# Later split and beta work on GpSimd in the third stage, an earlier output norm and a shorter filler in the fifth, in a two-layer vision tower

## What was changed

Four tables and three counts change. In window 2 the high parts of attention weights 2 and 3 go from tiles 9 and 11 to 12 and 14, their low parts from 10 and 12 to 14 and 15. In windows 0 to 2 the four beta additions go from tiles 9, 10, 11, 12 to 12, 13, 13, 14; in window 3 they stay. In window 4 the centring goes from tiles 8, 8, 9, 9 to 7, 7, 8, 8, the last step of the output norm from 10, 11, 11, 12 to 9, 9, 10, 10, and the split of the last weight group from tile 13 to 12. Three `keep_busy` calls get fewer products: 8 to 2 in window 4; 5 to 4 in window 3 and 5 to 2 in window 4; 6 to 4 in window 3.

```diff
+    YLAST = plan(ystats=(5, 5, 6, 6), ymoments=6, centred=(7, 7, 8, 8), yadded=(9, 9, 10, 10))
+    BETA = [(12, 13, 13, 14)] * (NC - 1) + [(9, 10, 11, 12)]
...
-    SPLIT = {(0, 11): 0, (3, 12): 1, (3, 14): 2, (4, 2): 3, (4, 4): 4, (4, 6): 5, (4, 8): 6, (4, 10): 7, (4, 13): 8}
+    SPLIT = {(0, 11): 0, (3, 12): 1, (3, 14): 2, (4, 2): 3, (4, 4): 4, (4, 6): 5, (4, 8): 6, (4, 10): 7, (4, 12): 8}
-    AT_HIGH, AT_LOW = {3: 0, 4: 1, 9: 2, 11: 3}, {4: 0, 5: 1, 10: 2, 12: 3}
+    AT_HIGH, AT_LOW = {3: 0, 4: 1, 12: 2, 14: 3}, {4: 0, 5: 1, 14: 2, 15: 3}
...
-                    if w < NC and 9 <= t < 9 + NP:
-                        beta_added(w, t - 9)
+                    for p in range(NP):
+                        if w < NC and t == BETA[w][p]:
+                            beta_added(w, p)
...
-                        out_norm(t, w - 1, YPLAN)
+                        out_norm(t, w - 1, YLAST if w == NC else YPLAN)
...
                         if m == 1:
-                            keep_busy(8)
+                            keep_busy(2)
                         x_main_pe(pe, n_att(m + 1), m)
...
                         if m < 2:
-                            keep_busy(5)
+                            keep_busy(4 - 2 * m)
                         logits(m, m % 2)
...
                         if m == 0:
-                            keep_busy(6)
+                            keep_busy(4)
                         gates_pe(pe, M1, m, MC, gx1)
```

## What the kernel has to compute

```python
h = tok(x)                                   # patches @ W_proj + b, class token, + pos
h = h + attn0(ln(h))                         # 12 heads of 16, scores in a 64-wide latent space
h = h + ffn0(ln(h))
h = h + attn1(ln(h))
h = h + ffn1(ln(h))

def ffn0(x):                                 # 8 experts of width 256, top 2
    sparse = top2_normalised(softmax(gelu(x @ w1 + b1) @ w2 + b2))
    moe = sum_e sparse[e] * (gelu(x @ down_w[e] + down_b[e]) @ up_w[e])
    return layer_norm(x + moe) * gamma + beta

def attn1(x):                                # token statistics instead of a score matrix
    w = heads(x @ w_qkv)
    Pi = softmax(sum(normed(w)**2, -1) * temp)
    dots = sum_n (Pi / (sum(Pi) + 1e-8)) * w * w
    return (-(w * Pi) / (1 + dots)) @ w_out + b_out

def ffn1(x):                                 # 8 experts of width 192, top 2, plus a shared one of 768
    routed = sum_e gate[e] * ((silu(x @ w_gate[e]) * (x @ w_up[e])) @ w_down[e])
    shared = (silu(x @ ws_gate) * (x @ ws_up)) @ ws_down
    alpha = sigmoid(x @ sg_w + sg_b)
    return alpha * shared + (1 - alpha) * routed
```

## The kernel as it stood

| | |
|---|---|
| time, median of 3 | 514.41 us (514.04 to 515.44) |
| profiled execution | 515.08 us, span 513.3 us |
| TensorE matmul busy | 459.4 us (90%) |
| VectorE busy | 340.4 us (66%) |
| ScalarE busy | 274.2 us (53%) |
| GpSimd busy | 258.7 us (50%) |
| mean granted clock | 0.994 |
| 192 to 240 us (third window and its edges) | TensorE 38.4 of 48, VectorE 35.9, GpSimd 27.0 |
| 290 to 350 us (most of the fifth window) | TensorE 53.9 of 60, VectorE 51.9, GpSimd 50.7 |

### Its profile

The page is one execution under the profiler, slowest core; times in us unless marked ns, Lnnn a source line. Parts: engine busy times, 40 slices in busy tenths (PEclk is TensorE's granted clock), DMA queues, the critical chain, the costliest instruction groups (busy, mean ns, idle before and its releaser), DMA issues.

```text
span 513.3 us, 11125 instructions
## 1 busy us (share of the span) xinstructions
PE 459.4 (90%) x4050; PEld 436.9 (85%) x4050; DVE 340.4 (66%) x1055; ACT 274.2 (53%) x626; POOL 258.7 (50%) x318
## 2 busy tenths in 40 slices
PE   2989988899999998778989799998999999999992
PEld 2978977788998998777878798897999899899992
DVE  4546557646576746797866799788866787665541
ACT  4344546664667366755558756574357534533330
POOL 0655733545345423955557698865535362433341
PEclk9999999999999999999999999999999999999997
DMA  8900010400110024002005253021100030003000
GB/s 299 419 24 0 3 42 3 153 1 1 57 41 1 2 59 147 1 3 74 22 1 172 90 144 103 2 58 60 50 18 1 6 105 19 3 6 102 20 2 18
DMA packets 22071, 29.90 MB, mean 58 GB/s; under 512 B 7404, under 2 KB 17460, under 8 KB 21504
## 3 DMA queue, kind: packets, MB, share of 16 engines
q1 hardware_dynamic: 22016, 29.19, 17.4%
HBM read 28.18 MB, written 0.99 MB: 57 GB/s over the span
## 4 chain that ended last, share of the span: by engine, by line
PE 48%; DVE 21%; ACT 9%; issue 8%; POOL 5%; DMA 1%; DVEq 0%; POOLq 0%; SPq 0%; ACTq 0%
PE banks L222 21%; DVE z_raw L1745 3%; ACT xn L287 3%; PE banks L664 3%; PE banks L640 2%; PE banks L1972 2%; PE banks L1968 2%; PE banks L1973 2%; PE banks L1970 2%; PE banks L1969 2%; DVE score_max_recip L550 2%; PE banks L2086 2%; POOL z L1123 1%; DVE stats L264 1%; DVE ctx_low L1609 1%
## 5 line engine op out<-in xcount | busy, mean ns | idle before, releaser
L1123 POOL TENSOR_TENSOR z<-z_raw,zh 128x296 fp32r<-128x296 f32 x136 | 114.3, 842 | 178.6 <-ACT zh L1317 178.4
L1317 ACT ACTIVATE zh<-z_raw 128x296 fp32r<-128x296 f32 x136 | 60.7, 446 | 76.2 <-DVE z_raw L1745 75.9
L1732 DVE TENSOR_TENSOR z_raw<-gates,banks 128x296 f32<-128x296 f32 (+1 forms) x88 | 40.4, 459 | 33.7 <-PE banks L222 27.5
L1312 ACT ACTIVATE banks<-banks 128x296 f32<-128x296 f32 x72 | 29.1, 404 | 50.1 <-PE banks L222 50.0
L222 PE MATMUL banks<-xh,gate_up_high 128*128 128x296 f32 x144 | 46.4, 323 | 5.9 <-DVE z_raw L1745 3.2
L222 PE MATMUL banks<-xr,gate_up_low 128*128 128x296 f32 x144 | 43.1, 299 | 0.0
L222 PE MATMUL banks<-xl,gate_up_high 128*128 128x296 f32 x144 | 43.1, 299 | 0.0
L222 PE MATMUL banks<-xr,gate_up_high 128*128 128x296 f32 x144 | 43.1, 299 | 0.0
L222 PE MATMUL banks<-xh,gate_up_low 128*128 128x296 f32 x144 | 43.0, 299 | 0.0
L222 PE MATMUL banks<-xh,big 128*128 128x296 f32 x128 | 33.1, 340 | 9.5 <-DVE z_raw L1745 8.8
L1309 ACT ACTIVATE banks<-banks,pack 128x296 f32<-128x296 f32 x64 | 30.5, 477 | 17.5 <-PE banks L222 17.3
(11 more groups left out here) (279 smaller groups left out, 1513.3 us busy)
## 6 DMA issues: line engine op xcount, KB each, us to landing
gates<-gate_rows_of_chunks SPq DMA_DIRECT2D x68, 148.0 KB, 3.7
gate_up_low_raw<-in_w_ffn SPq DMA_DIRECT2D x9, 512.0 KB, 4.6
big_raw<-in_w_ffn SPq DMA_DIRECT2D x3, 1024.0 KB, 14.2
big_raw<-in_patches SPq DMA_DIRECT2D x3, 888.0 KB, 10.8
down_low_raw<-in_w_ffn SPq DMA_DIRECT2D x9, 128.0 KB, 4.4
mid_raw<-in_w_att SPq DMA_DIRECT2D x1, 1152.0 KB, 7.6
mid_raw<-in_patches SPq DMA_DIRECT2D x2, 444.0 KB, 4.4
out<-h SPq DMA_DIRECT2D x4, 222.0 KB
```

The costliest lines, as they stand in the source:

```text
L1123: pool.tensor_tensor(zl[:, s % RING1], zg[:, s % RING1], zh[:, s % RING1].bitcast(F32), ALU.subtract).then_inc(low_done, 1)
L1312: act.activation(gate_bank(s), gate_bank(s), ACT.Silu).then_inc(activated, 1)
L1317: act.activation(zh[:, s % RING1], zg[:, s % RING1], ACT.Copy).then_inc(high_done, 1)
L1732: dve.tensor_tensor(z[q:q + n], gates[e][q:q + n], banks[q:q + n, UP, 0:NT], ALU.mult).then_inc(times_up_done, 2 * n // 128)
```

## Measured

New time over old: 0.993, so faster.

The kernel takes 512.81 us (median of 20 runs, 509.73 to 516.28); the kernel before took 516.89 us in 20 runs of the same measurement, 2.5 us above the three runs that the forecast started from. The ratio is 0.993 with a 95% interval of 0.9912 to 0.9948: about 3.6 us faster, where 4.4 us were forecast.

A forecast was written before the change was run, and what follows sets the result against it. The prediction took TensorE, 90% busy, as the bound, held up in two places by other engines. Gains of 1.8 + 1.7 + 0.9 = 4.4 us gave 510.0 us, between 507.4 and 513.2 us.

The forecast's parts named there:

- 1.8 for the third window: Third window: 2.8 us of stretched output-norm steps back, less 1.0 us for the smaller split, net 1.8 us.
- 2.6 for the fifth: Fifth window: 1.7 us of waiting for the last weight group's low parts, plus 0.9 us for fewer constant products.
- the last term of the sum: Dropping 12 constant products frees 2.7 us of TensorE time; some is waited out behind VectorE, so 0.9 us counted.
- moving it gives back 2.8 us: Third window: two output-norm steps took 3.60 us beside a 1.83 us GpSimd split; moving the split returns 2.8 us.
- the smaller split: Third window, tile 15: about 1.0 us of GpSimd split ahead of the second attention's products, on the chain; 1.0 us lost.
- The strongest way to the slower side: Splits stretch token-weight steps, moved norm steps stretch, or the clock falls: 516.4 us; chance 0.06 for slower by over 0.3%.
- the beta additions had a part: Third window: taking the beta additions away from the stretched norm tiles, with the split, was to return the 2.8 us.
- the earlier norm and load: Fifth window: norm two tiles sooner, load about 5 us earlier, split one tile earlier; TensorE's 1.7 us wait goes.

## Looking back

### Why the prediction was right in the third window and wrong in the fifth

The change made the kernel 3.6 us faster (ratio 0.993, 0.9912 to 0.9948), where 4.4 us were forecast: 1.8 for the third window and 2.6 for the fifth. The forecast time, 510.0 us, stood on three runs of the kernel before at 514.41 us; 20 runs have it at 516.89 us, so that the 512.81 us after look like a smaller gain against the former than they are. The step that failed is the last term of the sum, 0.9 us for the fewer constant products, together with norm steps that were taken to move at no cost. The main cause of the 3.6 us is the move of two weight splits on GpSimd out of tiles 10 to 12 of the third window. With only these two moved to tiles 14 and 15, the kernel before went to a ratio of 0.9954 (0.9929 to 0.998), 2.4 us; with the beta additions moved as well, 0.9948, 2.7 us.

- That a GpSimd split stretched two norm steps on VectorE, and that moving it gives back 2.8 us: right. The pair went from 3.60 to 0.73 us and every trace with the late splits gained 2.87 us at that tile. The Trainium skill has the rule, in "SBUF — State Buffer", section "Who interferes with whom": a VectorE instruction with two SBUF inputs contends with a GpSimd instruction that reads SBUF. The trace agrees, since both norm steps read two SBUF tensors.
- That the smaller split, now ahead of the second attention's products on GpSimd, costs 1.0 us: right. It took 1.01 us, and all seven traces with the late splits lost 0.90 to 0.96 us there. Net, 1.9 us were gained where 1.8 were forecast, and 0.3 us more, not forecast, one tile earlier, where ScalarE's high part of the same weight had moved away. The strongest way to the slower side, splits at tiles 14 and 15 stretching VectorE's token-weight steps, did not show: these steps kept their durations (0.47 us for the widest, before and after).
- That the beta additions had a part: not seen. With them left in place the gain at that tile was the same 2.87 us.
- That the earlier norm and load remove TensorE's wait for the last weight group, 1.7 us: right in kind. The load was issued 10 us sooner, not 5, the wait of 1.71 us is gone, and 1.9 us were gained over tiles 11 to 16 with all constant products in place, 2.5 us with fewer. By the times, the early norm and load added to the third window's moves took the ratio from 0.9948 to 0.991, 2.0 us by the mid values, with overlapping intervals.
- That the fewer constant products give 0.9 us, and that the norm steps can be moved without cost: this failed. With the third window's moves and the fewer products, but the norm and the last split in their old places, the ratio was 0.9952, against 0.9948 without the fewer products; with the norm moved as well it was 0.993 with the fewer and 0.991 (0.9879 to 0.9941) with all products. By the mid values the cut cost 0.2 and 1.0 us where 0.9 were counted as gain; the intervals overlap, so the times show no gain rather than a loss. (Three of the twelve dropped products stand in the fourth window, where the traces gain nothing.)
- The forecast had 2.6 us for the whole fifth window, and the trace of the changed kernel lost 0.4 us over it (+2.87 and -2.47). Two costs stand against the gain.
- First, the two centring steps (which subtract the mean) that went to tile 8 took 6.00 us beside GpSimd instructions that followed each other almost without a gap; in the two traces with eight products at tile 8 the same pair took 4.94 and 4.96 us and tiles 5 to 11 lost 1.0 us, 0.70 of it at tile 7, ahead of that pair. The stretching as such is not new: the eight centring and last norm steps of the fifth window took 7.8 us of VectorE before, 8.8 us in the changed kernel and 7.7 us in these two traces; the move put more of it in one place, where TensorE waits.
- Second, with 2 instead of 8 constant products at tile 8, TensorE idled 0.57, 1.79 and 0.69 us around that stretch and its clock was at half speed from about 322.5 to 329.3 us; this makes the loss 2.9 us. With the eight products back alone the idle time of 1.79 us was 0.16 us, the clock stayed 1.00 and the loss was again 1.0 us. So in these traces the cut at tile 8 goes with a loss of 1.9 us, where it had been counted as a gain; how much of that comes from the stretch, which was 1.0 us shorter with the eight products, is not shown.
- The forecast named both, stretched norm steps and a falling clock, but only as the way to a slower kernel, and put nothing for them into the sum. In the trace of the changed kernel the third window gives 2.2 us and the fifth loses 0.4 us, 1.8 us together; the other 1.3 us by which this trace was ahead at its end lie in stretches that the change does not touch, 1.1 of it where the kernel before had waited for a load. That part is luck of the two executions.

What the traces do not settle is how often. The centring pair at tile 8 took 1.45, 1.45, 1.47, 2.14 and 7.46 us with the old placing and 4.94, 4.96 and 6.00 us with the new one, so the new one is worse than all but one of the old. What ends such a stretch is open. The low clock can also come with all constant products in place: with the late splits alone it was 0.83 from 340 to 350 us, behind a wait of 1.82 us for the last weight group. And an idle time need not bring it: in the kernel before it stayed 1.00 through 3.08 us. In the 20 runs of the changed kernel, the 9 with a mean clock of 0.989 or more have a median of 511.7 us, the other 11 one of 514.4 us: about 2.7 us go with a lower mean clock. The intervals of the whole change (0.9912 to 0.9948) and of the run with eight products back (0.988 to 0.9944) overlap, so that this better value rests on the trace and not on the times.

The section "Part 1: The HAM clock gate" of "TensorE: Matmul & The Clock Gate" in the Trainium skill has TensorE's clock at 1.2 GHz when it has been idle and 2.4 GHz when busy. The trace agrees here: the granted clock went to half after the idle times, and back to full while TensorE was busy; the 3.08 us of idle time at 1.00 in the kernel before show that not every one does it. By that rule the dropped products were not free; the forecast counted them as 2.7 us of TensorE time and not as what keeps the clock.

### What to carry to other kernels

Look for VectorE instructions with two SBUF inputs that run beside a GpSimd queue without gaps; one 1.83 us GpSimd instruction moved by a few tiles gave 2.87 us, and moving the VectorE steps within another unbroken stretch came with a loss of 1 us or more. Before cutting constant products that only keep TensorE busy, look at what TensorE would wait for behind them: here six of them, 1.4 us of TensorE time, stood ahead of a wait that varies from run to run, and the trace without them was 1.9 us slower there. When a change has several parts, compare where each tile starts in both traces; that parted a firm gain (2.87 us in all seven traces) from chance.

### What the runs showed of the hardware that was not expected

- A VectorE instruction with two SBUF inputs did not wait for one GpSimd instruction but through several in a row. Two such steps of 0.41 us each took 7.46 us, the first alone 7.13 us, beside GpSimd instructions of at most 1.29 us. The Trainium skill, in "SBUF — State Buffer", section "SBUF: two separate sides", lets whichever of the two starts first hold the port for its whole instruction; by that alone two steps would wait for at most two GpSimd instructions, about 2.6 us and their own 0.8 us. The measurement decides: the wait was longer than that.
- Whether VectorE gets in between two GpSimd instructions was not repeatable. The same pair at the same tile, started 0.15 and 0.16 us after the start of the same GpSimd split, took 2.14 us in one run and 7.46 us in another.
